# Tile 0's gathers ahead of the weight loads, weight preparations moved, other zero matmuls in the drain

**Profiler page.** The page is one execution under the profiler, slowest core; times in us unless marked ns, Lnnn a source line. Parts: engine busy times, 40 slices in busy tenths (PEclk is TensorE's granted clock), DMA queues, the critical chain, the costliest instruction groups (busy, mean ns, idle before and its releaser), DMA issues.

```text
span 504.2 us, 11464 instructions
## 1 busy us (share of the span) xinstructions
PE 397.5 (79%) x3794; PEld 261.5 (52%) x3794; DVE 360.8 (72%) x997; ACT 260.2 (52%) x563; POOL 257.9 (51%) x350
## 2 busy tenths in 40 slices
PE   3154576479787979999998999898989787866685
PEld 1032454246565656666666666665756555424343
DVE  6426589987887988888988988878778665633131
ACT  2115752345655758485666758484846543323220
POOL 7744353665665758585756767565525251412010
PEclk9776656788998999999999999999999998989799
DMA  6666432253857568998989698788886755354363
GB/s 181 182 189 203 95 72 46 46 115 68 156 96 129 106 129 148 150 137 155 145 131 157 142 144 148 133 129 146 130 140 120 118 97 108 75 85 63 73 115 85
DMA packets 198490, 61.62 MB, mean 122 GB/s; under 512 B 190048, under 2 KB 195840, under 8 KB 198432
## 3 DMA queue, kind: packets, MB, share of 16 engines
q1 hardware_dynamic: 196848, 56.57, 62.1%
q0 software_dynamic: 1584, 4.33, 2.9%
HBM read 11.85 MB, written 2.36 MB: 28 GB/s over the span
## 4 chain that ended last, share of the span: by engine, by line
PE 27%; DMA 20%; DVE 17%; issue 11%; SPq 10%; POOL 7%; ACT 7%; DVEq 0%; ACTq 0%; POOLq 0%
PE PS L1200 10%; DMA rTm<-split 9%; DMA rT<-split 4%; PE PS L1509 3%; DVE split L920 3%; DMA mT<-stage_r 3%; SPq L416 3%; POOL split L544 2%; PE PS L1564 2%; SPq L389 2%; SPq L411 2%; PE PS L1496 2%; SPq L429 2%; PE PS L1337 2%; SPq L406 1%
## 5 line engine op out<-in xcount | busy, mean ns | idle before, releaser
L920 DVE TENSOR_REDUCE split<-PS 128x16 f16<-128x2048 f32 x16 | 36.7, 2295 | 11.3 <-PE PS L1474 11.2
L535 POOL TENSOR_TENSOR rstdR<-rstdR,consts 128x1 f32<-128x1 f32 x16 | 8.7, 545 | 69.0 <-DVE rstdR L893 69.0
L1200 PE MATMUL PS<-wqkT_hi,xTP 128*128 128x512 f16 x64 | 24.6, 427 | 14.1 <-DMA xTP<-xsP 14.1
L997 ACT ACTIVATE xnR<-hres,nmeanR,rstdR 128x256 f32<-128x256 f32 x16 | 9.6, 600 | 49.6 <-DVE nmeanR L897 49.6
L541 POOL TENSOR_TENSOR stage_f<-stage_f 128x512 f32<-128x512 f32 x16 | 20.3, 1268 | 27.9 <-DVE stage_f L915 27.9
L1564 PE MATMUL PS<-w2q,mT 128*128 128x256 f16 x256 | 30.6, 273 | 4.0 <-DMA mT<-stage_r 3.6
L1546 PE MATMUL PS<-w1q,xTM 128*128 128x512 f16 x128 | 32.8, 379 | 1.0 <-DMA xTM<-xsM 1.0
L1152 ACT ACTIVATE vr<-PS 128x256 f32<-128x256 f32 x16 | 6.1, 383 | 49.6 <-PE PS L1200 49.6
L1420 PE MATMUL PS<-faT_hi,hgT 128*128 128x256 f16 x128 | 26.9, 297 | 5.4 <-DVE rope_sin L688 3.6
L1210 PE MATMUL PS<-proj_hi,qkT 128*128 128x176 f16 x128 | 24.0, 250 | 8.7 <-DVE qd L764 8.7
L1564 PEld LDWEIGHTS PS<-w2q,mT 128*128 128x128 f16 x256 | 24.5, 98 | 8.9 <-DMA mT<-stage_r 2.9
(11 more groups left out here) (290 smaller groups left out, 1393.7 us busy)
## 6 DMA issues: line engine op xcount, KB each, us to landing
out<-outb SPq DMA_DIRECT2D x16, 128.0 KB
w<-in_w1T SPq DMA_DIRECT2D x1, 1024.0 KB, 5.1
w<-in_w2T SPq DMA_DIRECT2D x1, 1024.0 KB, 8.1
stage_p<-in_wqkT SPq DMA_DIRECT2D x1, 512.0 KB, 4.0
stage_f<-in_fbT SPq DMA_DIRECT2D x1, 512.0 KB, 4.7
stage_f<-in_faT SPq DMA_DIRECT2D x1, 512.0 KB, 5.3
stage_r<-in_rwqk SPq DMA_DIRECT2D x1, 512.0 KB, 3.7
rT<-split SPq DMA_TRANSPOSE x32, 3.3
```

The lines of the kernel that those rows point to most:

```text
L920: v.tensor_reduce(slots(48)[:, 0:H, 0].rearrange("p (c j) -> p j c", j=4), PS[:, BANK["mk1"]:BANK["mk1"] + 4, :].rearrange("p j (c k) -> p ...
L1200: last = pe.matmul(dst, xT[x][:, xp, :], wp[:, c, :], start=(n == 0), stop=(n == 3 * KC - 1 and bias is None))
```

**Timings so far.**

- time, median of 3 runs: 508.78 us (507.33 to 510.99)
- profiled execution: 505.95 us, span 504.2 us
- TensorE busy: 397.5 us (79%)
- VectorE busy: 360.8 us (72%)
- ScalarE busy: 260.2 us (52%)
- GpSimd busy: 257.9 us (51%)
- mean granted TensorE clock: 0.915

**Task.**

```
h  = layernorm(word_emb[ids] + pos_emb[pos] + type_emb[type]) * gamma + beta
h += relu((performer(ln(h)) @ Wo.T + bo) @ Wfc.T + bfc)      # 16 heads, 44 random features exp(t - diag - max)
h += top2_of_32_prototypes(ln(h))                              # gates from distances, low-rank expert pairs B, A
h += causal_attention(rope(ln(h) @ Wq), rope(ln(h) @ Wk), ln(h) @ Wv) @ Wo
h += relu(ln(h) @ ternary(W1).T + b1) @ ternary(W2).T + b2
```

**Modification.** On SyncE the tables for positions, types, gamma and beta are loaded first, then a wait for tile 0's three gathers, and only then the weights of the first product, the projection and the store of `pt`. The loads of the second attention and of `w1` follow the first `qT` transpose, `w2` the second `PT`. On ScalarE `setup_p` goes behind tile 0's `Exn`, `setup_o` behind `kp`, `setup_r` behind `cth`; on VectorE `setup_p` goes behind `Pnm` and `setup_o2` behind `kd`; on TensorE the set-up product is cut in two, the second part behind `kbc`. The zero matmuls change: `pvx` of tile 13 gets 5, `m2` gets 5, 6 and 13 in tiles 13, 14 and 15 (before 2, 0 and 10), and `m1` none (before 3 in tile 15).

```diff
 WARM = {
+    "pvx": {13: 5, 15: 6},
     "rqk": {15: 3},
-    "s1": {15: 3},
+    "s1": {15: 5},
     "mk2": {15: 5},
-    "s2": {15: 2},
-    "pvx": {15: 6},
-    "m2": {13: 2, 15: 10},
-    "m1": {15: 3},
+    "s2": {15: 4},
+    "m2": {13: 5, 14: 6, 15: 13},
 }
-TERN_BANK = 5
+TERN_BANK = 3
 SET_BANK = 4
...
             def load_b():
-                sp.wait_ge(g_ok, 48)
                 matrix("B", wo, "wo")
...
             def load_r():
-                sp.wait_ge(T_ok["P"], 16)
                 matrix("R", rwqk, "rwqk")
...
-            def load_m():
-                sp.wait_ge(qT_ok, 16)
+            def load_w1():
                 get("M", w1[:, :].rearrange("p (c n) -> p c n", c=KC), A["w1T"].rearrange("(c p) n -> p c n", p=P))
+
+            def load_w2():
                 get("M", w2[:, :].rearrange("p (c n) -> p c n", c=FC), A["w2T"].rearrange("(c p) n -> p c n", p=P))
...
                     wait(sp, v_ok, t)
                     sp.dma_start_transpose(xT["P"][:, :, :], xs["P"][:, :]).then_inc(T_ok["P"], 16)
-                    if t == 0:
-                        load_r()
+                    if t == 1:
+                        load_w2()
                 elif op == "qT":
                     wait(sp, qlo_ok, t + 1)
...
                     sp.dma_start_transpose(qkT[:, :, :], qs[:, :, :].rearrange("p h d -> p (h d)")).then_inc(qT_ok, 16)
                     if t == 0:
-                        load_m()
+                        load_r()
+                        load_w1()
                 elif op == "qp":
                     wait(sp, qel_ok, t + 1)
...
             sp.dma_start(ids[:, :, :], A["ids"]).then_inc(ids_in, 16)
-            matrix("P", wqkT, "wqkT")
-            matrix("P", wvT, "wvT")
-            get("P", row["qk"][:, :], A["bqk"].partition_broadcast(BR))
             get("T", pos_rows, A["pos"])
...
             get("E", beta[:, :], A["beta"].partition_broadcast(P))
+
+            sp.wait_ge(g_ok, 48)
+            matrix("P", wqkT, "wqkT")
+            matrix("P", wvT, "wvT")
+            get("P", row["qk"][:, :], A["bqk"].partition_broadcast(BR))
             sp.wait_ge(proj_zero, 1)
...
             def setup_o2():
-                v.wait_ge(set_ps, 1)
+                v.wait_ge(set_ps, 2)
                 v.tensor_tensor(row["of"][:, :], PS[0:BR, SET_BANK, D:], row["of"][:, :], ALU.add).then_inc(v_set, 1)
                 v.tensor_scalar(row["p2"][:, :], PS[0:BR, SET_BANK + 1, D:D + PROTO], -1.0, None, ALU.mult).then_inc(v_set, 1)
-                lower(PS[:, SET_BANK:SET_BANK + KC, 0:D], whi["wof"][:, :, :], wlo["wof"][:, :, :], WS, 4)
-                lower_rows("of", WS, 5)
-                lower(protoT2[:, :, :], whi["protoT2"][:, :, :], wlo["protoT2"][:, :, :], WS, 6)
-                lower_rows("p2", 1.0, 7)
+                lower(PS[:, SET_BANK:SET_BANK + KC, 0:D], whi["wof"][:, :, :], wlo["wof"][:, :, :], WS, 7)
+                lower_rows("of", WS, 8)
+                lower(protoT2[:, :, :], whi["protoT2"][:, :, :], wlo["protoT2"][:, :, :], WS, 9)
+                lower_rows("p2", 1.0, 10)
...
             def setup_f1():
-                lower(fbT[:, :, :], whi["fbT"][:, :, :], wlo["fbT"][:, :, :], WS, 8)
+                lower(fbT[:, :, :], whi["fbT"][:, :, :], wlo["fbT"][:, :, :], WS, 4)
             def setup_f2():
-                lower(faT[:, :, :], whi["faT"][:, :, :], wlo["faT"][:, :, :], WS, 9)
-                v.wait_ge(a_set, 10)
+                lower(faT[:, :, :], whi["faT"][:, :, :], wlo["faT"][:, :, :], WS, 5)
+                v.wait_ge(a_set, 6)
                 v.tensor_copy(fb[0:2 * PROTO, :], fb_hi[0:2 * PROTO, :]).then_inc(v_set, 1)
-                lower(fbias[2 * PROTO:, :], fb_hi[2 * PROTO:, :], fb[2 * PROTO:, :], WS, 10)
+                lower(fbias[2 * PROTO:, :], fb_hi[2 * PROTO:, :], fb[2 * PROTO:, :], WS, 6)
                 v.tensor_scalar(temp[:, 1:2], temp[:, 0:1], -1.0, None, ALU.mult).then_inc(q_set, 1)
...
                         .then_inc(nm_ok["P"], 1)
                     if t == 0:
+                        setup_p()
                         setup_o1()
                 elif op == "qlo":
...
                     v.tensor_reduce(diag[:, :], sq[:, :, :], AX_X, ALU.add).then_inc(diag_ok, 1)
                     if t == 0:
-                        setup_o2()
                         setup_f1()
                 elif op == "qmx":
...
                     v.tensor_tensor(heads(kd), td(BANK["fK"]), per_head(kb), ALU.subtract).then_inc(kd_ok, 1)
+                    if t == 0:
+                        setup_o2()
                     if t == 1:
...
             setup_e()
-            setup_p()
             for op, t in due("DVE"):
...
             def setup_o():
-                a.wait_ge(v_set, 12)
+                a.wait_ge(v_set, 13)
                 upper(whi["wof"][:, :, :], PS[:, SET_BANK:SET_BANK + KC, 0:D], WS)
...
                     wait(a, esc_ok, t)
                     normalise(ehat[:, :], esum[:, :], "E")
+                    if t == 0:
+                        setup_p()
                 elif op == "Pxn":
                     wait(a, nm_ok["P"], t + 1)
...
                     a.activation(sq[:, :, :], by_head(PS[:, BANK["qk"], :]), ACT.Square, scale=0.125 ** 0.5 / WS).then_inc(sq_ok, 1)
                     if t == 0:
-                        setup_o()
                         setup_f()
                 elif op == "va":
...
                     a.activation(kp[:, :], ke[:, :], ACT.Identity, bias=FEATURE_EPS).then_inc(kp_ok, 1)
                     if t == 0:
-                        setup_r()
+                        setup_o()
                 elif op == "cth":
                     wait(a, ctxt_ok, t + 1)
                     wait(a, o_ok, t)
                     copy(cth[:, :, :], PS[0:MP, BANK["ctx"], 0:H * VA].rearrange("p (a b) -> p a b", a=HP)).then_inc(cth_ok, 1)
+                    if t == 0:
+                        setup_r()
                 elif op == "onh":
                     wait(a, on_ok, t + 1)
...
-            setup_p()
             for op, t in due("ACT"):
...
-            def setup_o():
+            def setup_o1():
                 pe.wait_ge(warm_ok, 1)
                 pe.wait_ge(load["B"], 16 * 6)
-                pe.wait_ge(v_set, 10)
-                pe.wait_ge(g_const, 23)
-                pe.wait_ge(rows_zero, 1)
                 for i in range(KC):
                     for c in range(KC):
-                        pe.matmul(PS[:, SET_BANK + i, 0:D], wo[:, c, i * P:(i + 1) * P], wfcT[:, c, :],
-                                  start=(c == 0), stop=(c == KC - 1))
+                        last = pe.matmul(PS[:, SET_BANK + i, 0:D], wo[:, c, i * P:(i + 1) * P], wfcT[:, c, :],
+                                         start=(c == 0), stop=(c == KC - 1))
+                last.then_inc(set_ps, 1)
+
+            def setup_o2():
+                pe.wait_ge(v_set, 10)
                 for c in range(KC):
...
                     issued["v"] += 1
                     if t == 0:
-                        setup_o()
+                        setup_o1()
                 elif op == "fQ":
                     wait(pe, qT_ok, 16 * (t + 1))
...
                     pe.matmul(PS[:, BANK["kbc"], 0:H], kmx_row[:, 0:1].to_broadcast([H, P]), ident[0:H, 0:H], start=True, stop=True)        .then_inc(kbc_ok, 1)
                     issued["kbc"] += 1
+                    if t == 0:
+                        setup_o2()
                 elif op == "ctx":
                     wait(pe, kp_ok, t + 1)
...
                 elif op == "of":
                     if t == 0:
-                        pe.wait_ge(v_set, 14)
+                        pe.wait_ge(v_set, 15)
                     wait(pe, T_ok["o"], 16 * (t + 1))
                     free("hP_ok", hP_ok, t)
...
                 elif op == "Ftr":
                     if t == 0:
-                        pe.wait_ge(v_set, 13)
+                        pe.wait_ge(v_set, 14)
                     wait(pe, xn_ok["F"], t + 1)
                     free("T_F", T_ok["F"], t)
...
                         pe.wait_ge(v_set, 33)
+                    wait(pe, T_ok["M"], 16 * (t + 1))
                     free("ml1_ok", ml1_ok, t)
...
                     free("oh_ok", oh_ok, issued["pvx"])
-                    keep_warm("m1", t)
-                    wait(pe, T_ok["M"], 16 * (t + 1))
                     for b in range(2):
```

**Predicted.** The prediction took the fill, where the change acts, to be bound by a chain through GpSimd and the DMA queue, not a busy engine. It summed 508.8 + 0.9 (start) + 0.5 (end) to about 510.0 us, range 503.0 to 515.5.

**After the run.** Slower: a run takes 0.77% more time than it did.

The changed kernel takes 514.64 us, median of 42 runs (506.97 to 520.26), against 509.36 us for the kernel before in the same sessions (42 runs, 502.4 to 514.4). The ratio is 1.0077, 95% interval 1.0049 to 1.0105: slower by 0.8%, about 3.9 us. Ratios here leave disturbed runs out and medians do not, so the two can differ. By the medians it is 5.3 us, 1.0%. The traced execution of the changed kernel took 518.77 us (span 517.0), 4.1 us over its median; its late part is read with care.

What follows compares the result with a forecast made beforehand.

Steps and rivals of the forecast that it cites:

- the sum: Whole kernel: 508.8 us plus 0.9 for the start and 0.5 for the drain, about 510 us.
- tile 0's transpose and first product come about 4.5 us later: Fill: the store of the combined table goes out late and tile 1's gather waits for it, delaying tile 0 about 4.5 us.
- Most of that is given back: Fill, fbT split and tile 1's normalise: with the output product's preparation moved, minus 3 to 4 us against plus 4.5.
- about 1 us: Fill, VectorE: the output product's preparation lands in its next gaps and adds about 1 us.
- plus 0.5 to 1.5: Start of the kernel: net delay of 0.5 to 1.5 us after the late store and what is given back.
- Gathers that land earlier thus buy nothing at that step: Tile 0's row sum at 12.67: it waits for GpSimd's own setup, its gathers having landed before, so no gain.
- The end, plus 0.5 us: Drain: moved and added zero matmuls, less about 0.5 us given back before the first FFN product, cost 0.5 us.
- perhaps half of it: Tile 13's value product: five more zeros add 1 to 2 us to TensorE, perhaps half of it to the chain.
- The strongest way to the other side: Transposes of tiles 0 and 1 run free of later loads; with shorter setup, 5 us net gain, giving 503.5 us.

**Why the prediction was right in its range and wrong in its sum.**

The prediction was 510.0 us with 503.0 to 515.5 and "within 1%" as the likeliest outcome. The time, 0.8% over before, lies inside, but the cost was near four us by the ratio (5.3 by the medians), and the sum has 1.4. That it lies inside is in part luck: the start came 5.1 us late where the prediction had 0.5 to 1.5, and the new zeros cost about 3 to 4.8 us where it had 0.5. Added up these would be 8 to 10 us, beyond the range; the measured cost is about half, and what takes the rest back is not accounted for.

**The main cause of the slowdown is the late store of the combined table.** SyncE issues in order, and the change put the wait for tile 0's gathers, three weight loads and eight small projection loads (3.81 us) in front of the store. Tile 1's gather reads that table and stands on GpSimd ahead of tile 0's own layer norm, so GpSimd idled 6.14 us and the first product came at 35.60 instead of 28.64. With the store alone put back in front of that wait, the ratio against before fell from 1.0077 to 1.0007 (0.9964 to 1.0050); with the zeros of before in both, the store's place was 514.44 against 503.96 us. The delay stayed: the attention residual of tile 11 comes at 403.5 to 411.6 us in the three traces with a late store and at 392.6 to 400.4 in the five others. The prediction named this mechanism and its size up to the gather: it had the store at 15.7, its landing near 19 and the gather right behind; measured are 16.30, 18.51 and 19.30.

**The step that failed first: "tile 0's transpose and first product come about 4.5 us later".** It was 7.0 (35.60 for 28.64), and 5.5 if one takes the other trace with the start of before, that of the kernel before with the new zeros (30.06). The gather itself was 4.8 late. The rest came behind it: the read of the table took 6.79 us to land where it had taken 5.06, and tile 0's chain on GpSimd passes through tile 1's sum, which waits for that read. Why the read was slower is open. Weight loads go out around it in both kernels, and the DMA engines were no busier during it (79% for 90%). Beside few other transfers it is quick: in the kernel before with the store alone moved late the read landed in 2.7 us, with the DMA engines busy for 22% of that stretch. The Trainium skill, "DMA: Bandwidth & Descriptors", section "Issuing engines are not separate DMA queues", says that transfers started by any engine share the same 16 DMA engines and interleave; the trace agrees, with 2.7 us beside few transfers and 5.06 beside many, though it does not separate this from other differences of the stretch.

**"Most of that is given back", minus 3 to 4 us: right in size.** From the first product to tile 0's query maximum it was 13.0 us before and 9.95 after, 3.1 given back. The output product's preparation behind the first keys made VectorE wait 3.52 us for ScalarE. That added 1.3 us up to tile 0's residual, which came 5.1 us late (69.89 for 64.75); the prediction had "about 1 us" for it.

**The start, "plus 0.5 to 1.5": mis-sized, and wrongly added up.** It was 5.1. The prediction's own terms, 4.5 less 3 to 4 and 1 for the preparation, make 1.5 to 2.5; the sum left out the last one. The other term that was off is the first product's delay, 7.0 for 4.5.

**"Gathers that land earlier thus buy nothing at that step": wrong by 1 us or more.** Tile 0's first sum came at 11.63, not 12.67. In this pair it was GpSimd's own setup that became shorter, as VectorE no longer split weights beside it. But two more traces have the start of the kernel before, and there the last gather landed later and the sum waited for it, 1.42 us with the new zeros and 2.05 us with the store alone moved late:

```profile
13.07 1.04 POOL L486 TENSOR_TENSOR escaled<-emb 128x256 f32<-128x256 f32 x1 [1.42 <-DMA emb_type<-in_type,ids]
```

```profile
13.64 0.72 POOL L487 TENSOR_TENSOR escaled<-emb 128x256 f32<-128x256 f32 x1 [2.05 <-DMA emb_type<-in_type,ids]
```

With the gathers ahead of the weights the sum starts at 11.50 to 11.85 in all five traces. So the step gains 0.8 to 2.1 us, partly from gathers that land earlier and partly from the shorter setup; the one trace of before that the prediction could read did not show the first part.

**The end, plus 0.5 us: mis-sized.** The new zeros alone cost a ratio of 1.0062 (1.0015 to 1.0109) in the kernel before, about 3 us, and 4.8 us (508.77 against 503.96) in the changed kernel with the store early. The five in front of tile 13's value product are issued once the exponentials are done and stood on the chain of waits with 2.29 us. The stretch from tile 12's attention residual to tile 13's, in which they lie, became 1.1 us longer, so "perhaps half of it" was right for the share, and a little low for the size. The six for tile 14's second FFN product outlast the wait that they were to fill by 0.7 us in one trace and not at all in another. This leaves 1 to 4 us of the cost unexplained. The prediction had no term for the granted clock. From tile 13's attention residual to tile 14's, where no zeros differ, all four traces with new zeros had 0.78 to 0.80 and took 23.7 to 24.4 us; three of the four with the old had 0.85 to 0.92 and took 22.3 to 22.4, the fourth 0.81 and 23.9. Whether the zeros bring this about is not shown.

**The strongest way to the other side came true in its time once the store was early; its mechanism is shown in part.** The prediction gave 503.5 us if the later loads and the shorter setup gained 5 us net. With the store early and the zeros as before, what remains of the change takes 503.96 us, ratio 0.9912 (0.9869 to 0.9954). The start is earlier: in the three traces with an early store tile 1's transpose goes out at 36.9 to 37.3 where it went at 43.33, and tile 0's residual comes at 62.2 to 64.4, against 64.8 and 67.4 in the two traces with the start of before. In the kernel before that transpose stood behind ScalarE's preparations, the last of which ended at 41.62, and not behind loads. But the head start is 2 to 3 us on average, not 4.5, and in the trace of the 503.96 us kernel it is lost on the way. Tile 11's attention residual comes there at 400.0, 4.0 us later than before, and the trace ends 1.3 us earlier because the stretch to tile 12's took 21.6 us at a granted clock of 1.00 and not 24.9 at 0.93, and that from tile 14's to tile 15's took 14.3 at 0.88 and not 16.3 at 0.79. Its 12 runs had a mean granted clock of 0.915, the 23 of the kernel before beside them 0.906. How much of the 0.9% is the moved loads and preparations and how much the clock stays open, and loads and preparations were not moved one without the other.

As ratios the parts read: loads and preparations moved (with them the gathers and the other bank of `TERN_BANK`), -0.9%; zeros, +1.0%; late store, +0.7%; together +0.8%. Each is the difference of two neighbours in one order of undoing, so that they add up says nothing, and another order gives other parts. Beside the late store the old zeros showed no gain (1.0111, 1.0033 to 1.0189), and beside the old zeros the store weighs 2.0%. What couples them was not tried.

**What to carry to other kernels.**

When loads on an in-order queue are reordered, follow every transfer behind the new wait, also the small ones, to its reader; a store that the next gather needs belongs in front of the wait. A delay in the fill is given back only where an engine's setup, and not the chain itself, stood in the way, so write down both ends of each link before netting them, and check that every term is in the sum. Zero matmuls are free only while TensorE waits for something else: put them in front of the wait, not behind it, and make them shorter than it. Take a second trace before you call 1 or 2 us of the start an effect: with the same start, tile 0's residual came at 64.8 us in one trace and at 67.4 in another.

**What the runs showed of the hardware.**

GpSimd runs slower beside a busy VectorE. Its selects before, with VectorE busy for 1.48 of the 1.54 us from 10.84 to 12.38:

```profile
10.84 0.73 POOL L577 TENSOR_SCALAR_AFFINE_SELECT mask_f<-mask_f 128x128 f32<-128x128 f32 x1
11.53 0.85 POOL L579 TENSOR_SCALAR_AFFINE_SELECT pair_mask<-pair_mask 88x136 f32<-88x136 f32 x1
```

and after, with VectorE idle from 10.45 to 12.69:

```profile
10.70 0.29 POOL L578 TENSOR_SCALAR_AFFINE_SELECT mask_f<-mask_f 128x128 f32<-128x128 f32 x1
10.95 0.39 POOL L580 TENSOR_SCALAR_AFFINE_SELECT pair_mask<-pair_mask 88x136 f32<-88x136 f32 x1
```

The same instructions take 2.2 to 2.5 times as long. The Trainium skill, "GPSIMD Engine Reference", section "Architecture", says that GpSimd's SBUF ports are shared with VectorE; the two traces fit that. It does not come from the moved loads: in the kernel before with the store alone moved late, VectorE began its weight splits at 11.85 and not at 9.52, and the same selects ran beside an idle VectorE:

```profile
10.63 0.29 POOL L577 TENSOR_SCALAR_AFFINE_SELECT mask_f<-mask_f 128x128 f32<-128x128 f32 x1
10.88 0.39 POOL L579 TENSOR_SCALAR_AFFINE_SELECT pair_mask<-pair_mask 88x136 f32<-88x136 f32 x1
```
